# Score pass with six units of kept columns a graph and rows projected ahead of the softmax

**Profiler page.** One profiled execution on the slowest core, in us unless ns is written; L12 is line 12 of the kernel. 1 busy time (PEld: TensorE's weight loads), 2 busy tenths in 40 slices (PEclk: granted clock), 3 DMA queues, 4 the chain that ended last, 5 costly groups with the idle time before them and its releaser, 6 DMA issues.

```text
span 2406.7 us, 35438 instructions
## 1 busy us (share of the span) xinstructions
PE 2015.1 (84%) x12869; PEld 798.3 (33%) x12869; DVE 2112.7 (88%) x2615; ACT 2196.0 (91%) x3084; POOL 47.8 (2%) x50
## 2 busy tenths in 40 slices
PE   5777767888888888888888888887898988888986
PEld 4555543323232323232323232322122222222225
DVE  5888868999999999999999999998888888888866
ACT  5999977999999999999999999996999999999985
POOL 0000000000000000000000000000000001000000
PEclk8999989999999999999999999998999999999997
DMA  4111105444444444444444444444899899999962
GB/s 117 41 40 43 45 15 173 180 169 179 169 179 169 180 168 180 169 180 168 180 169 180 169 180 169 180 168 160 335 352 348 330 346 341 339 337 333 336 238 71
DMA packets 230499, 470.46 MB, mean 195 GB/s; under 512 B 53496, under 2 KB 144312, under 8 KB 213944
## 3 DMA queue, kind: packets, MB, share of 16 engines
q1 hardware_dynamic: 229264, 467.84, 52.4%
q10 hardware_dynamic: 1064, 0.36, 0.1%
HBM read 254.19 MB, written 213.91 MB: 194 GB/s over the span
## 4 chain that ended last, share of the span: by engine, by line
ACT 37%; DVE 26%; issue 19%; PE 17%; DMA 1%; ACTq 0%; SPq 0%; POOLq 0%; POOL 0%; DVEq 0%
PE banks L875 8%; ACT diff L610 7%; DVE diff L1222 6%; ACT hcopy L622 5%; ACT yt L627 5%; ACT habs L622 5%; DVE diff L1351 5%; ACT hcopy L654 4%; DVE ring L1094 4%; ACT habs L654 3%; PE banks L789 2%; ACT diff L654 2%; DVE diff L1236 2%; PE banks L799 2%; DVE ring L1112 1%
## 5 line engine op out<-in xcount | busy, mean ns | idle before, releaser
L875 PE MATMUL banks<-diff,w1t 128*64 128x512 f32 x5136 | 1211.7, 602 | 170.7 <-DVE diff L1236 56.3
L1222 DVE TENSOR_TENSOR diff<-ring 128x2048 f32<-128x2048 f32 x352 | 802.6, 2288 | 93.2 <-PE banks L875 93.2
L875 PEld LDWEIGHTS banks<-diff,w1t 128*64 128x64 f32 x5136 | 340.8, 136 | 906.6 <-issue 786.7
L1236 DVE TENSOR_SCALAR diff<-diff 128x2048 int32<-128x2048 int32 x354 | 415.5, 1220 | 0.0
L1351 DVE TENSOR_TENSOR diff<-ring 128x2048 f32<-128x2048 f32 x128 | 300.1, 2344 | 8.2 <-PE banks L875 8.0
L610 ACT ACTIVATE diff<-banks 128x2048 f32<-128x2048 f32 x128 | 238.4, 1862 | 1.8 <-PE banks L890 1.8
L622 ACT ACTIVATE hcopy<-banks 128x1024 f32<-128x1024 f32 x192 | 194.1, 1019 | 26.5 <-PE banks L875 26.5
L622 ACT ACTIVATE habs<-banks 128x1024 f32<-128x1024 f32 x192 | 194.0, 1019 | 25.9 <-PE banks L875 25.9
L627 ACT ACTIVATE yt<-hcopy,par 128x2048 f32<-128x2048 f32 x96 | 192.4, 2005 | 3.1
L627 ACT ACTIVATE yt<-habs,par 128x2048 f32<-128x2048 f32 x96 | 192.4, 2004 | 3.1
L890 PE MATMUL banks<-pick,yt 32*128 32x256 f32 x2560 | 183.8, 401 | 1.0 <-ACT ring L593 1.0
(11 more groups left out here) (217 smaller groups left out, 1932.2 us busy)
## 6 DMA issues: line engine op xcount, KB each, us to landing
diff<-kept_two SPq DMA_DIRECT2D x86, 1024.0 KB, 7.2
kept_two<-hcopy SPq DMA_DIRECT2D x128, 512.0 KB, 2.9
kept_two<-habs SPq DMA_DIRECT2D x128, 512.0 KB, 2.9
hcopy<-kept_two SPq DMA_DIRECT2D x42, 1024.0 KB, 7.2
kept_one<-hcopy SPq DMA_DIRECT2D x64, 512.0 KB, 2.6
kept_one<-habs SPq DMA_DIRECT2D x64, 512.0 KB, 2.6
hcopy<-kept_one SPq DMA_DIRECT2D x64, 512.0 KB, 7.8
habs<-kept_one SPq DMA_DIRECT2D x64, 512.0 KB, 7.9
```

The lines of the kernel that those rows point to most:

```text
L875: last = nc.tensor.matmul(dst[half * O:(half + 1) * O, bank * BANK:(bank + 1) * BANK], w1t[:, :], src[:, m * BANK:(m + 1) * BANK], start=T ...
L1222: v.tensor_tensor(shaped(diff[:, c % ND, :]), xj, xi_, ALU.subtract).then_inc(sub_done, 1)
L1236: v.tensor_scalar(bits, bits, ABS_BITS, None, ALU.bitwise_and).then_inc(abs_dve, 1)
```

**Old kernel.**

| | before |
|---|---|
| median of 3 runs | 2411.68 us (2410.97 to 2411.91) |
| profiled execution | 2408.98 us, span 2406.7 us |
| ScalarE (ACT) busy | 2196.0 us, 91% |
| VectorE (DVE) busy | 2112.7 us, 88% |
| TensorE (PE) busy | 2015.1 us, 84% |
| DMA engines, main queue | 467.84 MB, 52.4% of 16 engines' span |

**Computes.**

```python
D = jnp.abs(x[:, :, None, :] - x[:, None, :, :])
h = jnp.einsum('bijc,oc->bijo', D, W1) + b1           # 128 -> 64
m = jnp.mean(h, axis=(0, 1, 2))
v = jnp.mean((h - m) ** 2, axis=(0, 1, 2))
h = (h - m) / jnp.sqrt(v + EPS) * g1 + be1
h = _leaky(h)
s = jnp.einsum('bijo,uo->biju', h, W2)[..., 0] + b2[0]
s = jnp.where(A_init > 0, s, NEG)
A = jax.nn.softmax(s, axis=-1)
y = jnp.einsum('bij,bjc->bic', A, x)
y = y @ Wg.T + bg
# y: batch norm over all rows, leaky; then
out = jnp.concatenate([x, y], axis=2) @ Wt.T + bt     # residual and layer norm follow
```

**Modification.** The kept chunks of a graph are stored as six units of 2048 columns (two DRAM tensors become one). The single kept chunks of steps 0 and 2 form one unit, those of steps 4 and 6 another. A unit is loaded by one transfer and activated by one instruction; its buffer, one of five (before: four of 1024 columns and three of 2048), is free after the last step that uses it. The aggregation is reordered: `x @ Wg.T` is computed from the rows ahead of the softmax and `bg` is added on VectorE; the probabilities are divided by their sum before they are transposed; one product then gives `y` already transposed. The aggregate's own normalisation, transposition and copy are gone. Masking, `y_out` and `y_statistics` stand at other steps, and the loop behind the last graph is five steps shorter.

```diff
+    UNIT_AT = (0, 1, 0, 2, 3, 4, 3, 5)
+    UNIT_STEP = (0, 1, 3, 4, 5, 7)
+    UNIT_END = (2, 1, 3, 6, 5, 7)
+    UNITS, NU = 6, 5
-    LAST = B * PAIRS + 28
+    LAST = B * PAIRS + 23
-        kept1 = [hcopy[:, 2, :], hcopy[:, 3, :], habs[:, 0, :], habs[:, 1, :]]
-        kept2 = [diff[:, 2, :], diff[:, 3, :], hcopy[:, 0:2, :].rearrange("p q n -> p (q n)")]
+        units = [hcopy[:, 0:2, :].rearrange("p q n -> p (q n)"), hcopy[:, 2:4, :].rearrange("p q n -> p (q n)"),
+                 habs[:, 0:2, :].rearrange("p q n -> p (q n)"), diff[:, 2, :], diff[:, 3, :]]
...
             def load_kept(b, kk):
+                if kk not in UNIT_STEP:
+                    return
+                u = UNIT_STEP.index(kk)
+                m = b * UNITS + u
+                if m >= NU:
+                    sp.wait_ge(sr_ready, (m - NU) // UNITS * PAIRS + UNIT_END[(m - NU) % UNITS] + 1)
+                sp.dma_start(units[m % NU], kept[b, u, :, :]).then_inc(unit_loaded[m % NU], 16)
...
# ScalarE, activate(b, kk)
                     leaky(fresh[n % 2], rps[n % 2]).then_inc(b_fresh, 1)
-                    act.wait_ge(one_loaded[n % NS], 16 * (n // NS + 1))
-                    leaky(kept1[n % NS], kept1[n % NS]).then_inc(b_act, 1)
-                else:
-                    act.wait_ge(two_loaded[n % NQ], 16 * (n // NQ + 1))
-                    leaky(kept2[n % NQ], kept2[n % NQ]).then_inc(b_act, 1)
+                if kk in UNIT_STEP:
+                    m = b * UNITS + UNIT_AT[kk]
+                    act.wait_ge(unit_loaded[m % NU], 16 * (m // NU + 1))
+                    leaky(units[m % NU], units[m % NU]).then_inc(b_act, 1)
...
-                if kk == 7 and 3 <= b <= B + 2:
-                    aggt_out(b - 3)
-                if kk == 2 and 4 <= b <= B + 3:
-                    y_out(b - 4)
+                if kk == 5 and 3 <= b <= B + 2:
+                    y_out(b - 3)
...
# TensorE
+            def project_rows(b):
+                if b >= 2:
+                    pe.wait_ge(y_copied, b - 1)
+                for t in range(NT):
+                    off = b * RING + t * WRAP
+                    last = nc.tensor.matmul(xgp[:, t * C:(t + 1) * C], ring[:, off:off + P], wgt[:, :], start=True, stop=True)
+                last.then_inc(xg_ready, 1)
             def transpose_probs(b):
-                pe.wait_ge(prob_ready, b + 1)
+                pe.wait_ge(prob_scaled, b + 1)
...
-            def aggregate(b): ...
-            def transpose_agg(b): ...
-            def second_projection(b): ...
+            def weigh_rows(b):
                 pe.wait_ge(probt_copied, b + 1)
+                pe.wait_ge(xg_added, min(b + 2, B))
+                for jt in range(NT):
+                    last = nc.tensor.matmul(yp, bass.AP(yt, b * N + jt * C, [[B * N, P], [1, C]]), probt[:, jt, :],
+                                            start=(jt == 0), stop=(jt == NT - 1))
+                last.then_inc(y_ready, 1)
...
-                if kk == 0 and 3 <= b <= B + 2:
+                if kk == 1 and 3 <= b <= B + 2:
                     transpose_probs(b - 3)
                 if kk == 3 and 3 <= b <= B + 2:
-                    aggregate(b - 3)
-                if kk == 5 and 3 <= b <= B + 2:
-                    transpose_agg(b - 3)
-                if kk == 0 and 4 <= b <= B + 3:
-                    second_projection(b - 4)
+                    weigh_rows(b - 3)
+                if kk == 0 and 2 <= b <= B + 1:
+                    project_rows(b - 2)
...
# VectorE
-            def normalise_agg(b):
+            def scale_probs(b):
                 dve.wait_ge(prob_ready, b + 1)
                 v.reciprocal(small[:, 6:8], small[:, 4:6]).then_inc(den_ready, 1)
-                dve.wait_ge(agg_ready, b + 1)
                 dve.wait_ge(den_ready, b + 1)
                 for t in range(NT):
-                    last = v.tensor_scalar(agg[:, t, :], agp[:, t * C:(t + 1) * C], small[:, 6 + t:7 + t], None, ALU.mult)
-                last.then_inc(agg_copied, 1)
+                    last = v.tensor_scalar(prob[:, t, :], prob[:, t, :], small[:, 6 + t:7 + t], None, ALU.mult)
+                last.then_inc(prob_scaled, 1)
+
+            def take_rows(b):
+                dve.wait_ge(xg_ready, b + 1)
+                v.tensor_tensor(bass.AP(yt, b * N, [[B * N, P], [C, NT], [1, C]]), xgp.rearrange("p (t c) -> p t c", t=NT),
+                                bass.AP(bgb, 0, [[C, P], [0, NT], [1, C]]), ALU.add).then_inc(xg_added, 1)
...
+                if kk == 4 and 2 <= b <= B + 1:
+                    add_upper(b - 2)
                 if kk == 5 and 2 <= b <= B + 1:
-                    add_upper(b - 2)
-                if kk == 6 and 2 <= b <= B + 1:
                     masked(b - 2)
-                if kk == 5 and 3 <= b <= B + 2:
-                    normalise_agg(b - 3)
-                if kk == 3 and 4 <= b <= B + 3:
-                    y_statistics(b - 4)
+                if kk == 0 and 3 <= b <= B + 2:
+                    scale_probs(b - 3)
+                if kk == 6 and 3 <= b <= B + 2:
+                    y_statistics(b - 3)
+                if kk == 1 and 2 <= b <= B + 1:
+                    take_rows(b - 2)
```

More of the change, by code:

```diff
@@ L58, in gnn_pair_kernel @@
     STEPS = (0, 4, 1, 5, 2, 6, 3, 7)
-    NS, NQ = 4, 3
+    UNIT_AT = (0, 1, 0, 2, 3, 4, 3, 5)
+    UNIT_STEP = (0, 1, 3, 4, 5, 7)
+    UNIT_END = (2, 1, 3, 6, 5, 7)
+    UNITS, NU = 6, 5
     EVENS, ODDS, SQUARES = 0, B * NR, B * NR + B * NK
@@ L63, in gnn_pair_kernel @@
     WIN = PAIRS + RECTS - 1
-    LAST = B * PAIRS + 28
+    LAST = B * PAIRS + 23
     assert N == 2 * P and C == P and 2 * O == P and CHUNKS == 16 and HC == 2 * BANK
     scratch = nc.dram_tensor("ring_scores", (B, N * HALF), F32)
-    kept_one = nc.dram_tensor("kept_one", (B, RECTS, P, HC), F32)
-    kept_two = nc.dram_tensor("kept_two", (B, RECTS, P, CH), F32)
+    kept = nc.dram_tensor("kept", (B, UNITS, P, CH), F32)
     xrows = nc.dram_tensor("xrows", (TILES * P, C), F32)
@@ L104, in gnn_pair_kernel @@
         btb = sb("btb", [P, C])
+        bgb = sb("bgb", [P, C])
         small = sb("small", [P, 64])
@@ L131, in gnn_pair_kernel @@
         agg = sb("agg", [P, NT, C])
-        aggt = sb("aggt", [P, N])
         tokeep = [hcopy[:, q, :] for q in range(4)] + [habs[:, q, :] for q in range(4)]
-        kept1 = [hcopy[:, 2, :], hcopy[:, 3, :], habs[:, 0, :], habs[:, 1, :]]
-        kept2 = [diff[:, 2, :], diff[:, 3, :], hcopy[:, 0:2, :].rearrange("p q n -> p (q n)")]
+        units = [hcopy[:, 0:2, :].rearrange("p q n -> p (q n)"), hcopy[:, 2:4, :].rearrange("p q n -> p (q n)"),
+                 habs[:, 0:2, :].rearrange("p q n -> p (q n)"), diff[:, 2, :], diff[:, 3, :]]
         fresh = [habs[:, 2, :], habs[:, 3, :]]
@@ L163, in gnn_pair_kernel @@
         ppt = ps[3][:, 0:BANK]
-        agp = ps[3][:, BANK:BANK + 256]
+        xgp = ps[3][:, BANK:BANK + 256]
         yp = ps[3][:, BANK + 256:2 * BANK]
@@ L222, in gnn_pair_kernel @@
         kept_stored = [sem(f"kept_stored_{q}") for q in range(KB)]
-        one_loaded = [sem(f"one_loaded_{q}") for q in range(NS)]
-        two_loaded = [sem(f"two_loaded_{q}") for q in range(NQ)]
+        unit_loaded = [sem(f"unit_loaded_{q}") for q in range(NU)]
         pick_built = sem("pick_built")
@@ L261, in gnn_pair_kernel @@
         probt_copied = sem("probt_copied")
[L262 to L265, removed]
+        prob_scaled = sem("prob_scaled")
+        xg_ready = sem("xg_ready")
+        xg_added = sem("xg_added")
         y_ready = sem("y_ready")
@@ L309, in kept_before, with unit_of @@
             return sum(c not in REDONE for c in ORDER[:j])
+        def unit_of(k, tp):
+            step = STEPS.index(k)
+            return UNIT_AT[step], (k % 2 if k < RECTS else tp)
         def pe_before(j):
@@ L343, in _ @@
             sp.dma_start(btb[:, :], bt.rearrange("(a n) -> a n", a=1).to_broadcast([P, C])).then_inc(par_loaded, 16)
+            sp.dma_start(bgb[:, :], bg.rearrange("(a n) -> a n", a=1).to_broadcast([P, C])).then_inc(par_loaded, 16)
             for col, v in enumerate([b1, g1, be1]):
@@ L350, in _ @@
             sp.dma_start(par[:, 4:5], b2.rearrange("(a n) -> a n", a=1).to_broadcast([P, 1])).then_inc(par_loaded, 16)
-            for col, v in ((5, bg), (6, gg), (7, beg)):
+            for col, v in ((6, gg), (7, beg)):
                 sp.dma_start(par[:, col:col + 1], v.rearrange("(n a) -> n a", a=1)).then_inc(par_loaded, 16)
@@ L390, in keep @@
                 sp.wait_ge(kept_copied, n + 1)
-                dst = kept_one[b, k, :, :] if k < RECTS else kept_two[b, k - RECTS, :, tp * HC:(tp + 1) * HC]
+                u, half = unit_of(k, tp)
+                dst = kept[b, u, :, half * HC:(half + 1) * HC]
                 sp.dma_start(dst, tokeep[n % KB]).then_inc(kept_stored[n % KB], 16)
@@ L688, in probs_out @@
                 nc.scalar.activation(probt[:, :, :], ppt.rearrange("p (t n) -> p t n", t=NT), ACT.Copy).then_inc(probt_copied, 1)
```

(24 more changed lines are left out.)

**Effect.** Change in run time: -0.94%.

The changed kernel takes 2387.78 us (median of 4 runs, 2386.45 to 2389.64) against 2411.55 us (four runs, one more than in the table above): ratio 0.9906, 95% interval 0.9894 to 0.9918, 23.8 us less. It lies in the forecast range, 13.8 us above the point of 2374 us. It was the slowest of its four, and the one profiled before (2408.98 us) lay 2.6 us under its median, hence 19.3 here and 23.8 by the medians.

What follows compares the result with a forecast made beforehand. ScalarE was taken to bound the second pass, with three engines level after the change. From 2411.7 us, 35 us over 32 graphs and 3 us of drain came off: about 2374 us, range 2350 to 2402.

Steps and rivals of the forecast that it cites:

- What bounds the pass: Second pass: ScalarE bounds it, busy 76.14 of 80 us, against 72.38 on TensorE and 71.28 on VectorE.
- The work shed on ScalarE: Second pass, per graph: four 1024-column activations become two of 2048, 0.8 us less; the transposed aggregate's copy, 0.36 us, goes.
- The exponentials' wait: Second pass: exponentials wait 0.96 us a graph for VectorE's last masking step; masking one step earlier removes it whole.
- The gain of 35 us over 32 graphs: Second pass: a graph falls from about 20.5 to 19.4 us, 1.1 us less, 35 us over 32 graphs.
- Why a graph takes 19.6 us and not ScalarE's 18.4: Second pass: ScalarE alone 18.4 us a graph, but three engines stand level and buffers are held longer, so 19.4 expected.
- The 18.7 us of DMA a graph: Second pass: the DMA engines move the same bytes and still need 18.7 us a graph.
- The drain and the first pass: Behind the last graph, a transposition and a copy go, 2 to 3 us less; first pass only writes to other addresses.

**Why the forecast came true, and where it missed.**

The kernel got 23.8 us faster (ratio 0.9906, 0.9894 to 0.9918), where 38 us were forecast. The main cause is that VectorE no longer stands still for `y`. Before, it took the statistics of `y` at step 3 of a graph, one step behind ScalarE's copy of `y`, and waited there for that copy, 50.6 us in the pass; so its masking came late and ScalarE's exponentials waited 26.0 us for it. In the change the copy stands at step 5 and the statistics at step 6; VectorE waits 1.4 us for it, and the exponentials' wait is 0.3 us at most. With the statistics alone moved to step 6 in the kernel before, the kernel took 2398.4 us, 11.9 less, though its drain was 3.3 us longer: some 15 us of the pass, where the whole change gives some 21.5. In the profiled executions its pass took 627.0 us, the whole change's 627.5, and the old one 646.5. The rest of the change sheds 23.5 us more of ScalarE's busy time than that kernel (617.5 to 594.0), and its waits for loads grow by 23.2 us (9.3 to 32.5), so nearly all of that was given back. What the whole change would give with VectorE still standing for `y` was not measured; the six units alone, where it stood 45.6 us, gave 10 us.

**What bounds the pass: right.** ScalarE was said to bound it. Once its waits went, the pass became shorter; with half of each load left out ScalarE is busy 98% of the pass, VectorE 96%, and a graph takes 18.8 us. The two stand nearly level there.

**The work shed on ScalarE: right in kind, over-sized.** The copy of the aggregate is gone, and two activations of 1024 columns (1252 ns each) became one of 2048 at 2091 ns. The forecast took the difference of these durations, 0.8 us a graph, and 0.36 us for the copy, 1.16 in all. ScalarE's busy time in the pass fell from 19.34 to 18.56 us a graph, 0.78. Durations count an overlap of some 0.11 us twice: an activation of 1024 columns that lasts 1.24 us is followed after 1.13 us, one of 2048 that lasts 2.09 after 1.98. So merging sheds about 0.3 us a pair, and in the kernel with the six units alone it shed 0.51 us a graph. The Trainium skill, "ScalarE: Activation LUTs", section "What ACT_TABLE_LOAD costs", gives an activation a fixed part beside 0.833 ns a column and adds about 93 ns to it for each operand that is a pointer; for one with both scale and bias as pointers that makes about 1226 and 2079 ns, an estimate from the page. The trace agrees within 30 ns.

**The exponentials' wait: right that it would go, wrong why.** The forecast put it down to masking one step earlier. With masking put back to its old steps in the changed kernel the time was 2387.0 us and the wait 1.1 us. VectorE's stand for `y` was the reason: with the statistics at step 6 and masking at its old steps in the kernel before, the wait in the pass went too. Whether masking one step earlier would have been enough by itself was not tested. The wait was also sized on one graph, 0.96 us, where the mean over the pass is 26.0 / 32 = 0.81.

**The gain of 35 us over 32 graphs: the mis-sized term.** It was 1.1 us a graph and measured 0.59 (20.20 to 19.61, or 19.0 us in all). Against the forecast pace, 0.3 us a graph or 9.6 us lies in the base: 20.5 us were read from one graph, while the mean over the pass is 646.5 / 32 = 20.20. The rest is 19.61 against the 19.4 forecast, 6.7 us. By terms, the forecast had 2.1 us shed and 1.0 given back; measured are 1.6 shed (0.78 of work, 0.81 of the wait) and 0.97 more of waits for loads (1.4 to 32.5 us). So what was given back was sized right, and what was shed was half a microsecond too large.

**Why a graph takes 19.6 us and not ScalarE's 18.4: right in kind, the cause only in part.** Waits for loads were expected from three engines standing level and from buffers held over two steps. ScalarE does wait 32.5 us for loads in the changed kernel. The held buffers alone do not cause it: with the units alone ScalarE waits 2.7 us, and with the old buffers but the rest of the change it waits 20.3. SyncE's queue has a share. Between 1850 and 2170 us it stands 66.8 us (24.1 before) until the scores' store has landed, then issues seven small loads, and the kept loads come behind them. With GpSimd issuing those seven instead, the waits fell to 13.4 us and the kernel took 2372.4 us. That move also cut the DMA packets from 39229 to 27221 in those 320 us and brought the kept loads in faster (7.2 to 7.5 us instead of 8.1 to 8.5), so how much is the order of issue and how much the packets stays open. The stand by itself is not enough: with the units alone it was 57.3 us with 2.7 us of waits for loads, and with the statistics alone moved 63.0 us with 9.3. The Trainium skill, "DMA: Bandwidth & Descriptors", section "Anatomy of one DMA — SWDGE (gpsimd) path", says that DMA engines never wait on a semaphore and that the issuing sequencer does. The trace agrees as to the sequencer: SyncE issues nothing from its wait for the store until that has landed, and the next kept loads 4.5 us after it. Simply moving the seven loads two steps later made the kernel 17.7 us slower, as TensorE then waited 63.4 us for the blocks; the waits for loads were still 26.8 us, and the mean granted clock was lower (0.967 to 0.975 against 0.976 to 0.980).

**The 18.7 us of DMA a graph: wrong.** It was the busy share, 0.91, times the time of a graph. In the changed kernel the share is 0.90 of 19.61 us, or 17.6, at 349 GB/s, against 0.91 at 338 before, so the engines moved more bytes in a second at the same share.

**The drain and the first pass: right.** The drain fell from 26.0 to 23.7 us, 2.3 where 2 to 3 were forecast. It is the new aggregation's: without the units the drain is 23.9 us. The score pass starts at 1686.4 us against 1685.5.

**Why the parts do not add up.** The units alone gave 10 us, the rest of the change alone 19.6, both 23.8. With the rest alone ScalarE already waits 20.3 us for loads, and with the units added 32.5, so most of what the units shed turns into waiting. That the units add anything on top of the rest, 3.6 us by the medians, is within the intervals' overlap and stays open. Why SyncE stands longer for the store than before was not tested; that the loads had enough slack before, while ScalarE also waited for VectorE, is argued and not shown.

**What to carry to other kernels.**

When an engine waits for a late result, read the list of waits of the engine that makes it: a harmless statistic placed a few steps too early held up everything behind it, and moving that one call gave most of the shortening of the pass. Size a saving per iteration on the mean over the pass, not on one iteration, and the saving of a merged instruction on the distance between starts, not on durations, which overlap here by 0.11 us. Before shedding work on the bounding engine, look at what the DMA-issuing queue waits for in order: a wait for one transfer to land holds back every load written behind it. Whether that costs anything depends on the slack of the loads; here it cost little until the other waits were gone.

**What the runs showed of the hardware.**

The DMA busy share is not a measure of work done. Between 1700 and 2280 us (stretch, its length; busy us of PE, PEld, DVE, ACT, POOL; clock, DMA share, GB/s) the kernel before, the changed kernel, the one with half of each unit loaded and the one with GpSimd issuing the block loads show:

```profile
1700.00:2280.00 580.00, 520.85 (x3249) 150.99 (x3245) 513.71 (x519) 554.35 (x559) 38.84 (x28) 1.00 0.91 338
```

```profile
1700.00:2280.00 580.00, 525.02 (x3252) 153.63 (x3250) 543.65 (x573) 549.14 (x492) 39.95 (x29) 1.00 0.90 349
```

```profile
1700.00:2280.00 580.00, 541.54 (x3385) 162.84 (x3381) 562.07 (x594) 570.09 (x514) 48.32 (x30) 1.00 0.65 198
```

```profile
1700.00:2280.00 580.00, 535.83 (x3293) 161.11 (x3287) 551.26 (x575) 556.68 (x498) 181.12 (x232) 0.98 0.96 355
```

At 198 GB/s the share is 0.65, 57% of the rate of 349 at 72% of its share; the small block loads are the same in that run, and the kept loads' rows half as long. A share of 0.91 left room for 3% more bytes a second without rising.
